# Attention's output product: three products of split operands, or one product in plain fp32

**Trace summary.** The page is one execution under the profiler, slowest core; times in us unless marked ns, Lnnn a source line. Parts: engine busy times, 40 slices in busy tenths (PEclk is TensorE's granted clock), DMA queues, the critical chain, the costliest instruction groups (busy, mean ns, idle before and its releaser), DMA issues. The chain is left out here.

```text
span 2240.5 us, 40923 instructions
## 1 busy us (share of the span) xinstructions
PE 2100.4 (94%) x16432; PEld 1468.5 (66%) x16432; DVE 1144.6 (51%) x1680; ACT 1265.4 (56%) x1762; POOL 277.4 (12%) x279
## 2 busy tenths in 40 slices
PE   6999998999999999999999997699998869999998
PEld 4666776566666665666656664477776657888886
DVE  6666786633333333333333332566666655555553
ACT  4666777766666665666656663334333226666664
POOL 1111111000000000000000000210000013444442
PEclk9999999999999999999999999799999979999999
DMA  8999999221222221222212210321111126767764
GB/s 327 337 330 338 338 366 348 91 71 53 71 71 71 62 72 30 71 71 71 72 53 71 68 33 10 119 87 65 57 57 38 54 95 189 198 181 187 189 184 74
DMA packets 182633, 295.24 MB, mean 132 GB/s; under 512 B 9189, under 2 KB 116312, under 8 KB 171736
## 3 DMA queue, kind: packets, MB, share of 16 engines
q1 hardware_dynamic: 155352, 189.74, 26.3%
q0 software_dynamic: 27136, 103.41, 14.6%
HBM read 189.83 MB, written 103.28 MB: 131 GB/s over the span
## 5 line engine op out<-in xcount | busy, mean ns | idle before, releaser
L558 ACT ACTIVATE hidden<-ps_hid 128x1536 f32<-128x1536 f32 x208 | 302.1, 1453 | 354.5 <-PE ps_hid L406 313.9
L434 PE MATMUL ps_h<-wfold_b,g_sb 128*128 128x512 f32 x1536 | 368.4, 395 | 0.0
L434 PEld LDWEIGHTS ps_h<-wfold_b,g_sb 128*128 128x128 f32 x1536 | 283.6, 188 | 80.8 <-issue 23.6
L356 PE MATMUL ps_y<-xs,adjT 32*128 32x512 f32 (+1 forms) x5120 | 303.3, 392 | 8.8 <-DVE xs L672 8.8
L356 PEld LDWEIGHTS ps_y<-xs,adjT 32*128 32x128 f32 (+1 forms) x5120 | 232.5, 164 | 84.3 <-issue 18.8
L434 PE MATMUL ps_h<-wfold_a,g_sb 128*128 128x512 f32 x960 | 230.9, 395 | 0.0
L406 PE MATMUL ps_hid<-y_split,w1t 32*128 32x512 f32 x2184 | 203.1, 427 | 21.4 <-issue 5.6
L755 DVE COPY g_raw<-ps_g 128x512 f32<-128x512 f32 x104 | 71.9, 692 | 292.1 <-PE ps_g L418 287.4
L406 PEld LDWEIGHTS ps_hid<-y_split,w1t 32*128 32x128 f32 x2184 | 105.2, 185 | 161.1 <-DVE g_raw L755 74.8
L434 PEld LDWEIGHTS ps_h<-wfold_a,g_sb 128*128 128x128 f32 x960 | 177.2, 188 | 50.1 <-issue 14.6
L418 PE MATMUL ps_g<-hidden,w2pair 128*32 128x512 f32 x1664 | 206.3, 614 | 0.0
(11 more groups left out here) (166 smaller groups left out, 2784.0 us busy)
## 6 DMA issues: line engine op xcount, KB each, us to landing
x_in<-in_x SPq DMA_DIRECT2D x32, 1656.0 KB, 11.2
y_dram<-y_out POOLq DMA_DIRECT2D x32, 1024.0 KB, 6.8
w_in<-in_L_ffn_w SPq DMA_DIRECT2D x32, 1024.0 KB, 6.8
y_dram<-y_out POOLq DMA_DIRECT2D x32, 640.0 KB, 8.1
y_turned<-y_dram SPq DMA_DIRECT2D x32, 640.0 KB, 5.5
y_turned<-y_dram SPq DMA_DIRECT2D x64, 256.0 KB, 3.1
y_turned<-y_dram SPq DMA_DIRECT2D x32, 512.0 KB, 4.7
wp_in<-in_L_tok_wp SPq DMA_DIRECT2D x32, 256.0 KB, 3.7
```

Of the source, the lines that this page charges most:

```text
L356: last = nc.tensor.matmul(ps_y[0:nn, j, q, :], adjT[rows, a, c, n0:n0 + nn], xs[rows, u, v, c, :], start=(c == 0 and n == 0), stop=(c == L ...
L434: last = nc.tensor.matmul(ps_h[:, s, :], g_sb[:, i % SLOTS, a, cols], wfold_at(v, 2 * n + c), start=(n == 0 and c == 0 and m == 0), stop=( ...
L558: nc.scalar.activation(hidden[:, i % SLOTS, 0:NQ - 1, :], ps_hid[:, 0:NQ - 1, :], ACT.Gelu).then_inc(gelu_done, 1)
```

**Old kernel.**

| what | before |
|---|---|
| time, median of 3 runs | 2241.38 us (2241.15 to 2242.71) |
| span of the profiled execution | 2240.5 us (its own time 2242.4 us) |
| TensorE matmuls (PE) busy | 2100.4 us, 94% |
| VectorE (DVE) busy | 1144.6 us, 51% |
| ScalarE (ACT) busy | 1265.4 us, 56% |
| stretch of attention | about 1401 to 1842 us from the span's start |

**Reference program.**

```python
def attn(x, W_in, b_in, Wq, Wk, Wv, W_out, b_out):     # x: layernorm(h), 256 x 16 x 512
    x_mid = (x @ W_in + b_in).reshape(B, N, HEADS, DIM_HEAD).transpose(0, 2, 1, 3)
    q, k, v = x_mid @ Wq, x_mid @ Wk, x_mid @ Wv
    q = softmax(q, axis=-1)
    k = softmax(k, axis=-2)
    kv = einsum('bhns,bhnc->bhsc', k, v)
    qkv = einsum('bhns,bhsc->bhnc', q, kv).transpose(0, 2, 1, 3).reshape(B, N, INNER)
    return qkv @ W_out + b_out                          # W_out: 512 x 512

h = tokenizer(x, ...)
h = h + attn(layernorm(h), ...)
h = h + ffn(layernorm(h), ...)
```

**Patch.** W_out is loaded as fp32 straight to its place, and neither it nor the mixed rows are split. ScalarE copies each tile of mixed rows once, as fp32, and that copy releases TensorE, both for the output product and for the next tile's mixing. The output product of a tile is four plain fp32 matmuls of 128 rows by 512 columns in place of twelve fp32r ones of the same shape.

```diff
-        w_out = sb("w_out", [P, PARTS, KD, D], F32R)
+        w_out = sb("w_out", [P, KD, D])
...
-        oT = sb("oT", [P, 2, PARTS, KD, P], F32R)
+        oT = sb("oT", [P, 2, KD, P])
...
-                sp.dma_start(w_out_raw, W_out.rearrange("(k p) n -> p k n", p=P)).then_inc(w_out_loaded, 16)
+                sp.dma_start(w_out[:], W_out.rearrange("(k p) n -> p k n", p=P)).then_inc(w_out_loaded, 16)
...
                 def out(b, t):
                     if b == 0 and t == 0:
-                        pe.wait_ge(w_out_low, 1)
+                        pe.wait_ge(w_out_loaded, 16)
                     pe.wait_ge(oT_copied, TILES * b + t + 1)
                     if b or t:
                         pe.wait_ge(out_added, TILES * b + t)
-                    terms = [(i, a, v) for i in range(KD) for a, v in PRODUCTS]
-                    for n, (i, a, v) in enumerate(terms):
-                        last = nc.tensor.matmul(ps_out[:], oT[:, t % 2, a, i, :], w_out[:, v, i, :],
-                                                start=(n == 0), stop=(n == len(terms) - 1))
+                    for i in range(KD):
+                        last = nc.tensor.matmul(ps_out[:], oT[:, t % 2, i, :], w_out[:, i, :], start=(i == 0),
+                                                stop=(i == KD - 1))
                     last.then_inc(out_filled, 1)
...
-                            nc.scalar.copy(oT[:, step % 2, PART_HIGH], ps_oT[:]).then_inc(oT_high, 1)
+                            nc.scalar.copy(oT[:, step % 2], ps_oT[:]).then_inc(oT_copied, 1)
...
-                act.wait_ge(w_out_loaded, 16)
-                nc.scalar.copy(w_out[:, PART_HIGH], w_out_raw).then_inc(w_out_high, 1)
...
-                def split_oT(b, t):
-                    dve.wait_ge(oT_high, TILES * b + t + 1)
-                    nc.vector.tensor_tensor(oT[:, t % 2, PART_LOW], ps_oT[:], high(oT[:, t % 2, PART_HIGH]),
-                                            ALU.subtract).then_inc(oT_copied, 1)
...
-                        if 2 <= step <= TILES + 1:
-                            split_oT(b, step - 2)
...
-                dve.wait_ge(w_out_high, 1)
-                nc.vector.tensor_tensor(w_out[:, PART_LOW], w_out_raw, high(w_out[:, PART_HIGH]), ALU.subtract
-                                        ).then_inc(w_out_low, 1)
...
-                dve.wait_ge(w_out_low, 1)
```

More of the change, by code:

```diff
@@ L967, in attention_block @@
         w_in_low = sem("w_in_low")
-        w_out_high = sem("w_out_high")
-        w_out_low = sem("w_out_low")
         pair_loaded = sem("pair_loaded")
@@ L994, in attention_block @@
         oT_filled = sem("oT_filled")
-        oT_high = sem("oT_high")
         oT_copied = sem("oT_copied")
@@ L1013, in attention_block @@
         w_raw = qv[:, 1].rearrange("p t k c -> p (t k c)")[:, 0:KD * D].rearrange("p (k n) -> p k n", k=KD)
-        w_out_raw = scores[:].rearrange("p u h q t -> p (u h q t)").rearrange("p (k n) -> p k n", k=KD)
         def rows_of(b, t0=0, t1=TILES):
```

**Outcome.** New time over old: 1.0074, so slower.

The changed kernel takes 2258.47 us (2256.07 to 2260.88, 4 runs) against 2241.64 us of the kernel before (2241.15 to 2242.71, 4 runs): 16.8 us more, a ratio of 1.0074 with a 95% interval of 1.0057 to 1.0092, so it is slower, by less than one per cent. Its profiled execution took 2259.66 us, with a span of 2258.0 us.

The account below looks back on a forecast made before the run. The prediction took TensorE to be the limit in attention, busy 46.11 of 50 us. It summed 2241.4 + 20.5 (dearer products) - 2.5 (missing subtractions) = 2259.4 us, range 2253 to 2264.

Parts of the forecast that it names:

- Reading the price from another stage: Output product in attention: four plain fp32 matmuls priced from the tokenizer's fold, eight records in 3.70 us against 3.06 us.
- The split of W_out: Ahead of attention's output products: this split runs under the first projection, so removing it gives nothing.
- the size of what comes back: Attention: removing VectorE's subtractions returns 2.5 us, since most end before TensorE asks for their tile.
- a wait of 3.17 us in the last but one block: There the subtraction delays the logits copy and the bank-freeing addition; without it the copy goes about 2 us earlier.
- some tenths elsewhere: Other attention blocks: a small return from the missing subtractions, counted inside the 2.5 us taken off.
- the 18.0 us that were forecast: Attention's net growth: 20.5 us for 32 dearer output products, less 2.5 us for the missing subtractions.
- The rival of no loss: Attention: all 32 subtractions are waited for, 22.1 us return, giving 2239.8 us; chances 0.02 for faster, 0.03 for the same.

**Why the forecast of slower was right, and where its sum was not.**

**The main cause.** The plain fp32 product takes more of TensorE than the split one, and TensorE sets the pace of attention. Twelve fp32r matmuls of 128 rows by 512 columns took 3.06 us, four plain fp32 ones take 3.70 us: 0.64 us for each of 32 tiles, 20.5 us. With VectorE's subtraction kept in its place and only the product changed, the kernel took 2261.93 us, and a steady block of four tiles (from the key product of the fifth block to that of the sixth) grew from 46.93 to 49.49 us, which is 0.64 us a tile. The Trainium skill, "FP8 and Floating Point Precision", section "TensorE Precision Notes", has true fp32 as four passes through the array. An estimate from that figure, with an fp32r matmul counted as one pass, has the change go from 12 passes to 16 for each tile. The trace agrees with it in direction alone. A plain matmul left two records, 0.43 us apart, where the twelve fp32r records came in 3.06 us, about 0.25 us each. Measured, four plain matmuls cost 21% more than twelve fp32r ones, and not a third more.

**Reading the price from another stage was sound.** The forecast took the 3.70 us from the tokenizer's fold, which uses the same shapes and types, as eight records. The changed output product has eight records in 3.70 us.

**The split of W_out gave nothing, as forecast.** With it put back, attention took 450.0 us and 450.1 us without it, and the kernel 2258.43 us against 2258.47 us.

**The step that failed is the size of what comes back.** The forecast took off 2.5 us, for a wait of 3.17 us in the last but one block and some tenths elsewhere. From the second block's key product to the end of attention the stretch grew by 14.1 us and not by 20.5 us, so 6.4 us came back. Over the output products of the first six blocks 1.7 us came back, where the forecast had some tenths. Over those of the last two blocks 4.7 us did: their stretch grew by 0.4 us, where eight products make 5.1 us. The wait did fall as described, from 3.17 to 0.87 us, which is 2.3 us. Left out of the sum was what stood behind the wait: there the granted clock fell, and the next product took 4.58 us in place of 3.06 us. In the changed kernel that product ran at full clock, in 3.67 us, and the clock fell only later. From the start of that product to the start of the last block's first output product lie 20.06 us before and 18.19 us after, though the product itself is 0.64 us longer, so about 2.5 us came back behind the wait.

**That a wait of TensorE pulls the clock down is supported, and not settled.** In the kernel before, with twelve matmuls of no use put into that wait (2.90 us of it), the product behind it took 3.04 us, the way from it to the last block's first product 16.90 us in place of 20.06 us, and the last two blocks 92.27 us in place of 95.00 us. The clock fell in both traces behind a later wait, of 4.38 us before and 3.98 us with the first wait filled, but it came back sooner there: about 12 to 17 us behind the start of the product it was 1.00, the upper of its two levels (2.4 GHz), and 0.50, the lower (1.2 GHz), in the kernel before. Over all eight traces the clock fell during the product behind waits of 3.17 and 3.16 us and behind one of two waits of 2.54 us, and held behind the other and in the four traces where this wait was 0.88 us or less. Against a fixed rule stands another wait of TensorE, of 3.30 to 3.32 us in stage A of the last but one block, which no edit changes: the clock fell behind it in seven traces (0.66 over five us in the kernel before) and held at 1.00 in the one with the other wait filled. So a part of what that single trace gained may be the execution's own. The Trainium skill, "TensorE: Matmul & The Clock Gate", section "What's actually happening", has the array's slow clock as the resting state that activity lifts. The trace agrees in so far as the clock fell behind waits and came back while TensorE worked.

**The cause of the give-back was only in part the one named.** The forecast put it down to the subtraction. With the subtraction kept and the product alone changed, the last two blocks grew by only 1.1 us, so 4.0 us came back there with the subtraction in its place: 0.63 us because the longer product fills a part of the wait, and most of the rest behind the wait, where the clock held for the next product and was down for a shorter time after it. From the start of the product behind it to the start of the last block's first product lie 17.04 us with the subtraction kept, against 20.06 us before. Without the subtraction in the kernel before, the last two blocks lost 6.7 us; taken out beside the plain product it is worth 0.6 us there and 0.19 us in each steady block. The two parts of the change overlap: they shorten the same wait, and the time that a fallen clock costs behind it can be won only once. How the clock falls was not the same in each run: with the subtraction put back beside the plain product in the last but one block alone, and a wait of 2.54 us, the next product took 5.12 us and the last two blocks 97.31 us; with it put back everywhere, and the same wait, they took 3.67 us and 96.07 us. So the split of the 4.7 us between the parts of the change is known only to about a microsecond.

**The forecast of 2259.4 us lay 0.9 us from the 2258.47 us measured by luck: two misses cancelled.** Attention grew by 14.1 us, 3.9 us less than the 18.0 us that were forecast. The time grew by 16.8 us. Of the 2.7 us between these, 1.2 us lie behind attention: 398.1 us before and 399.3 us after. But over all traces that stretch took 398.1 to 398.8 us in four with the old product and 398.5 to 399.3 us in four with the new one, so the two groups overlap. It went with the granted clock. In the windows of five us that begin 10 us behind the turn of the expert biases the clock was 0.88 before and 0.57 after, and 0.68 in the kernel before without the subtraction, where the stretch took 398.8 us.

```profile
1852.40:1857.40 5.00, 5.00 (x23) 4.08 (x22) 0.29 (x1) 2.30 (x3) 1.45 (x2) 0.88 0.93 302
```

```profile
1868.70:1873.70 5.00, 5.00 (x17) 3.99 (x16) 0.30 (x1) 1.31 (x2) 1.46 (x2) 0.57 0.90 273
```

What is left, about 1.5 us, would have to lie ahead of attention, in code that the change does not touch. Attention began 2.1 us later in the changed kernel's trace, but over eight traces of kernels with the same tokenizer that point lies between 1404.4 and 1409.0 us. Whether the change has a part in either stretch is not settled.

**The rival of no loss is refuted.** By it the 0.69 us subtraction would be waited for at every tile, which would have brought back 22.1 us. A steady block shows 0.18 to 0.19 us for its four tiles together, taken away or put back. VectorE makes the subtraction while TensorE runs products of other tiles. In the kernel before, this one ran inside the output product of the tile before it, which takes TensorE from 1615.86 us for 3.06 us:

```profile
1616.60 0.69 DVE L1461 TENSOR_TENSOR oT<-ps_oT,oT 128x512 fp32r<-128x512 f32 x1 [0.48 <-ACT oT L1341]
```

**What to carry to other kernels.**

Where TensorE sets the pace, price a change of matmul type by the same shape and type elsewhere in the same trace, start of the first record to end of the last, and multiply by the count; taking work from an engine that TensorE does not wait for hardly pays that back (0.19 us a block here against 2.56 us). Price a wait of TensorE together with what follows it: if the granted clock falls behind the wait, the wait costs more than its length (here 2.3 us came back from the wait and about 2.5 us behind it). In one trace filling it, even with useless matmuls, went with last two blocks that were 2.7 us shorter, which the times did not resolve. Two parts of a change that shorten the same wait do not add up, so measure each part alone before a sum is made of them.

**What the runs showed of the hardware that was not expected.**

A wait of 3.17 us on TensorE was followed by a granted clock that fell during the next product, which took 4.58 us in place of 3.06 us, and it did so in both traces of the kernel before. With 12 matmuls in the wait, 2.90 us long, the product took 3.04 us and the last two blocks became 2.7 us shorter. The length of a wait did not decide alone: after a wait of 2.54 us the next product took 3.67 us in one run and 5.12 us in another, and behind a wait of 3.3 us in stage A the same sixteen records took 4.01 us in the kernel before and 2.87 us in another trace.
